# B spread by bf16 matmuls, conv_w spread by matmul, x and out laid out by partition, own x_dbl ahead of near

## The chip, the cores and the metric

The kernel runs on all 8 cores of one Trainium2 chip, as one program. The metric is the device time of the slowest core in microseconds, as a median of several runs. Names of the engines here: TensorE (PE; its weight loads are PEld), VectorE (DVE), ScalarE (ACT), GpSimd (POOL) and SyncE (SP, which issues transfers).

## The reference

One layer: the normalised x goes through a Mamba block (projection, causal convolution of four taps, a recurrence over 16 states for each of 256 channels) and through a mixture of experts; both are added to x. x is 2 x 2048 x 128. The parts that the change touches are these.

```python
def _layernorm(x, axis=-1, eps=1e-05):
    m = jnp.mean(x, axis=axis, keepdims=True)
    v = jnp.var(x, axis=axis, keepdims=True)
    return (x - m) / jnp.sqrt(v + eps)
...
            xz = jnp.einsum('bld,ed->ble', x, W_in)
            u, z = jnp.split(xz, 2, axis=-1)
...
            u_c = jax.nn.silu(u_c)
            x_dbl = jnp.einsum('bld,ed->ble', u_c, W_x)
            dt_r, Bm, Cm = jnp.split(x_dbl, [DT_RANK, DT_RANK + D_STATE], axis=-1)
            dt = jax.nn.softplus(jnp.einsum('blr,dr->bld', dt_r, W_dt) + b_dt)
            A = -jnp.exp(A_log)
            def step(h, inp):
                dt_t, u_t, B_t, C_t = inp
                dA = jnp.exp(dt_t[..., None] * A)
                h = dA * h + (dt_t * u_t)[..., None] * B_t[:, None, :]
                y_t = jnp.einsum('bds,bs->bd', h, C_t)
                return (h, y_t)
...
            y = y + u_c * D
            y = y * jax.nn.silu(z)
            out = jnp.einsum('bld,ed->ble', y, W_out)
...
    xn = _layernorm(x, axis=-1)
    x = x + _L0_attn_ref(xn, ...) + _L0_ffn_ref(xn, ...)
```

## The kernel before

Each core computes 512 tokens of one sequence (its own part, `OWN`). A recurrence needs the state that enters this part, so each core also computes, without any exchange, the tokens in front of it as far as they matter: `NEAR` (112 tokens) and `DEEPER` (488 more). How far a state reaches back is the table `WIN`. If the data need more than that, a flag is set and every engine branches into code for the earlier parts (`where_asked`, `earlier_*`, lines 305 to 451). With this data the flag is zero and the branch jumps over it, once for the near states (r = 0, ahead of the loop) and once for the deep ones (r = 1, in step 20).

Every engine has its own stream of instructions, written out by hand, and waits on semaphores. The order of work is the order of the code, with the tables `PE_AT`, `ACT_AT`, `DVE_AT` and `POOL_AT` that say at which of the 32 steps of the loop a side job runs.

The start, up to the loop: SP loads x (tiles 4 and 5, tiles 6 to 8, then tiles 0 to 3 as x_deep), half of conv_w spread over the partitions, and the late weights. ScalarE's queue loads `early` (identity and w_u, later chan and w_x) and the other half of conv_w. VectorE takes mean and variance (L816, L819), POOL the inverse deviation (L537, L539), VectorE normalises (L824), TensorE transposes (L1060). The convolution of channel half 0 is done by TensorE from weights w_u times conv_w (L909, L629 for the other half; matmuls in L1064), that of half 1 by VectorE (L920, L923) from u before the convolution (`raw`), and the near part of half 0 by POOL (L549, L553). Silu gives u (L685 to L691). Both z products and their silus follow (L1123, L694). x_dbl of the near part and of the own part are matmuls (L1073), copied to SBUF by VectorE (L935, L953) and then written by SP to DRAM (`BC_rows`, L477, L479), from where they come back spread over 128 partitions: B_near (L484), B_all (L495, eight states of room, two a transfer) and C_all (L501, four states, two a transfer). dt is a matmul (L1081) and a softplus of three parts (L942, L701 and L703, L946), dtu is dt times u (L969). VectorE sums dt over the windows (`part_sum`, `window_sums`, L864 to L889), which needs the negated A from POOL (L569); from that TensorE and VectorE make the flag (L1098, L895).

The loop has 32 steps k, two channel halves h for each of 16 states. Per step ScalarE makes the decay (L720), VectorE bu = dtu times B (L982) and the scan over the 512 tokens (L1001), POOL hc = scan times C (L661), and TensorE adds hc into y (`state_sum`, L1177). dtu and bu are held in PSUM, four banks in all, the B rows in SBUF:

```python
                dve.tensor_tensor(bu[h][:, :], dtu[h][:, :], B_all[:, n % B_SLOTS, :], ALU.mult).then_inc(S["bu_done"], 1)
```

After the last step the gate by silu(z) (L1048), the output product (L1242), the sum with x (L1053) and the store in two halves (L525) follow.

## Time and profile before

| | us |
|---|---|
| median of 3 runs | 133.72 (133.61 to 134.03) |
| span of the profiled execution, core 3, the slowest | 132.8 |
| spans of the eight cores | 123.5 to 132.8 |
| VectorE busy | 102.8 |
| TensorE busy | 100.4 |
| POOL busy | 68.1 |
| ScalarE busy | 57.2 |
| bytes moved by DMA | 12.58 MB |

The span goes from the first to the last instruction of a core. Busy times are shares of one execution; no engine is busy throughout, and what counts is which wait ended last at each place. Line numbers are those of the kernel before.

### The profile page before, as it was taken

The page shows a single profiled execution, that of the slowest core. Times are in us where ns is not written, and L with a number is a line of the kernel's source. Part 1 is how long each engine was busy: PE and PEld are TensorE (multiplying, and loading weights), DVE is VectorE, ACT ScalarE, POOL GpSimd, SP SyncE. Part 2 cuts the span into 40 slices and gives each one's busy share as a digit, 9 for nine tenths or more (in the row PEclk, how much of TensorE's full clock was granted, in tenths as well). Part 3 has the DMA queues.
Part 4 walks back from the last instruction along what each step waited for, and adds up shares of the span by engine and source line. Part 5 has one row for each costly group of instructions (what it writes and reads, how often), then busy time and mean ns, then how long its engine had stood idle before and what let it go on. Part 6 is the DMA issues. An engine that isn't in the chain of part 4 may idle for free.

```text
span 132.8 us, 1069 instructions; the slowest of 8 cores (123.5 to 132.8 us)
## 1 busy us (share of the span) xinstructions
PE 100.4 (76%) x231; PEld 41.7 (31%) x231; DVE 102.8 (77%) x179; ACT 57.2 (43%) x109; POOL 68.1 (51%) x96
## 2 busy tenths in 40 slices
PE   6700899999999759799974099518979508999991
PEld 3200633433553212143311043104212103656561
DVE  0204678768419939999999999999399999999942
ACT  1200235669889900869950007991996000000000
POOL 1201186951301980894672498649995025776400
PEclk9996589886688866875888758885555755788888
DMA  4996100005624999849999930049105000500002
GB/s 101 84 254 216 53 0 0 2 20 70 172 102 138 126 180 311 219 52 108 82 131 186 313 145 0 0 105 157 59 2 158 0 0 0 157 6 0 0 0 79
DMA packets 9432, 12.58 MB, mean 95 GB/s; under 512 B 2235, under 2 KB 4754, under 8 KB 9418
## 3 DMA queue, kind: packets, MB, share of 16 engines
q1 hardware_dynamic: 8968, 11.88, 40.8%
q10 hardware_dynamic: 450, 0.55, 3.4%
q14 instruction: 11, 0.09, 0.4%
q8 instruction: 3, 0.05, 0.2%
HBM read 12.09 MB, written 0.34 MB: 94 GB/s over the span
## 4 chain that ended last, share of the span: by engine, by line
PE 26%; issue 25%; DMA 23%; DVE 11%; POOL 10%; SPq 2%; POOLq 0%; DVEq 0%
DMA B_all<-BC_rows 14%; PE y L1177 11%; DMA x_tok<-x 8%; POOL hc L661 5%; POOL w_input L581 4%; DVE ring L1001 4%; DVE bu L982 3%; PE bu L1064 3%; PE bu L1073 2%; PE post_bank L1188 2%; PE pre_bank L1188 2%; DMA BC_rows<-x_dbl 1%; PE bu L1117 1%; SPq L484 1%; PE pre_bank L1242 1%
## 5 line engine op out<-in xcount | busy, mean ns | idle before, releaser
L1177 PE MATMUL y<-hc,early_s 128*128 128x512 f32 x64 | 47.1, 857 | 20.3 <-POOL hc L661 20.1
L661 POOL TENSOR_TENSOR hc<-ring,C_all 128x512 f32<-128x512 f32 x31 | 39.5, 1285 | 35.9 <-DVE ring L1001 27.1
L1001 DVE TENSOR_TENSOR_SCAN ring<-ring,w_decay,bu 128x512 f32<-128x512 f32 x32 | 39.3, 1257 | 0.0
L982 DVE TENSOR_TENSOR bu<-dtu,B_all 128x512 f32<-128x512 f32 x32 | 20.5, 684 | 8.9 <-issue 6.7
L1177 PEld LDWEIGHTS y<-hc,early_s 128*128 128x128 f32 x64 | 13.5, 249 | 43.0 <-POOL hc L661 37.7
L720 ACT ACTIVATE ring<-dt,early_s 128x512 f32<-128x512 f32 x32 | 20.8, 710 | 0.6 <-issue 0.5
L991 DVE TENSOR_TENSOR_SCAN w_decay<-w_decay,w_input 128x228 f32<-128x228 f32 (+3 forms) x8 | 12.1, 1552 | 0.0
L816 DVE BATCH_NORM_STATS2 bn<-x_tok 128x6 f32<-128x128 f32 x9 | 2.0, 279 | 11.0 <-DMA x_tok<-x 11.0
L712 ACT ACTIVATE w_decay<-dt,early_s 128x56 f32<-128x56 f32 (+7 forms) x32 | 10.2, 400 | 0.0
L581 POOL TENSOR_TENSOR w_input<-w_dtu,B_deep 128x264 f32<-128x264 f32 (+4 forms) x5 | 7.4, 1487 | 0.0
L588 POOL TENSOR_TENSOR w_input<-w_dtu,B_near 128x224 f32<-128x224 f32 (+2 forms) x6 | 4.6, 794 | 4.1 <-DMA B_near<-BC_rows 4.1
L537 POOL TENSOR_SCALAR var_eps<-mv 128x2 f32<-128x2 f32 (+2 forms) x3 | 0.6, 195 | 11.4 <-DVE mv L819 11.4
L768 ACT ACTIVATE hid<-post_bank,early_s 128x512 f32<-128x512 f32 x2 | 1.4, 687 | 11.4 <-PE post_bank L1211 11.4
L1060 PE MATMUL y<-early_s,x_tok 128*128 128x128 f32 x1 | 0.4, 444 | 7.4 <-DVE xn_own L824 7.4
L1064 PE MATMUL post_bank<-xnT,w_conv 128*128 128x488 f32 x8 | 5.8, 868 | 0.0
L1104 PE MATMUL bu<-gates_c 128*88 128x352 f32 x10 | 4.7, 632 | 1.2 <-POOL gates_c L530 1.2
L881 DVE TENSOR_TENSOR win_sum<-win_sum 128x2 f32<-128x2 f32 x7 | 4.9, 698 | 0.2
L673 ACT ACTIVATE xnT<-y 128x256 f32<-128x256 f32 x1 | 0.4, 384 | 9.8 <-PE y L1060 9.8
L1064 PE MATMUL pre_bank<-xnT,w_conv 128*128 128x488 f32 x8 | 4.3, 686 | 0.0
L549 POOL TENSOR_SCALAR e_rows_sb<-soft,early_s 128x112 f32<-128x112 f32 x4 | 2.6, 655 | 3.0 <-ACT soft L677 3.0
L573 POOL TENSOR_TENSOR w_dtu<-dt,u 128x224 f32<-128x224 f32 (+1 forms) x2 | 2.9, 1447 | 1.6 <-DVE dt L946 1.6
L1064 PE MATMUL bu<-xnT,w_conv 128*128 128x512 f32 x8 | 3.6, 594 | 0.0
(167 smaller groups left out, 141.6 us busy)
## 6 DMA issues: line engine op xcount, KB each, us to landing
B_all<-BC_rows SPq DMA_DIRECT2D x8, 512.0 KB, 11.4
C_all<-BC_rows SPq DMA_DIRECT2D x8, 512.0 KB, 6.7
...
```

What stands on the lines that cost most here:

```text
L581: pool.tensor_tensor(w_input[:, :, AT[s] + 1:AT[s] + 1 + WIN[s]], w_dtu[:, :, win], b.broadcast_to([P, DC, WIN[s]]), ALU.mult).then_inc(S[ ...
L661: pool.tensor_tensor(hc[:, k % HC_SLOTS, :], ring[:, k % RING, :], C_all[:, n % C_SLOTS, :], ALU.mult).then_inc(S["hc_done"], 1)
L712: ins = act.activation(window(w_decay, h, s), dt[:, h, OWN0 - WIN[s]:OWN0], ACT.Exp, scale=A[:, h * NS + s:h * NS + s + 1])
L720: act.activation(ring[:, k % RING, :], dt[:, h, OWN], ACT.Exp, scale=A[:, h * NS + s:h * NS + s + 1]).then_inc(S["dA_done"], 1)
L881: dve.tensor_tensor(win_sum[:, :, s], win_sum[:, :, s], win_sum[:, :, before], ALU.add).then_inc(S["sum_whole"], 1)
L982: dve.tensor_tensor(bu[h][:, :], dtu[h][:, :], B_all[:, n % B_SLOTS, :], ALU.mult).then_inc(S["bu_done"], 1)
L991: dve.tensor_tensor_scan(w_decay[:, h, ahead:last], w_decay[:, h, ahead:last], w_input[:, h, ahead:last], 0.0, ALU.mult, ALU.add).then_inc ...
L1001: dve.tensor_tensor_scan(ring[:, k % RING, :], ring[:, k % RING, :], bu[h][:, :], enters, ALU.mult, ALU.add).then_inc(S["h_done"], 1)
L1064: return pe.matmul(dst, w_conv[:, k, h * P:(h + 1) * P], xnT[:, cols.start - HALO + k:cols.stop - HALO + k], start=(k == 0), stop=(k == KC ...
L1104: pe.matmul(bu[0][0:GK, 0:TT * GK], gates_c[:, 0, :], gates_c[:, :, :].rearrange("p n g -> p (n g)"), start=True, stop=True)
L1177: pe.matmul(y[k % DC][:, :], ident, hc[:, k % HC_SLOTS, :], start=False, stop=False, skip_group_check=True).then_inc(S["hc_used"], 1)
L1188: pe.matmul(o, hid[:, e, tok], w2_s[:, e, :], start=(n % (TT // HALVES) == 0 and e == 0), stop=False, skip_group_check=True)
```

## The change

Five things change together.

1. B is not written to DRAM and spread by transfers any more. The weights W_x are laid out so that x_dbl has 112 rows: B in rows 0 to 15, C in 16 to 31, the rank rows of dt from 32, and B again from 64 and from 96. POOL makes three bf16 parts of B (high, middle, low, whose sum is B exactly), and TensorE spreads state n over 128 partitions by one bf16 matmul with `pick_bf`, a table of ones that ScalarE makes. The result lies in PSUM, in a bank that alternates; dtu moves to SBUF and bu takes the place of the B bank for half 1. B for the states 0 and 1 is spread ahead of the loop, state n+2 at step 2n.
2. conv_w comes as one row of 4 KB and is spread by two matmuls with a row of ones; VectorE multiplies both halves with w_u from PSUM. POOL's four products go. There is one warm-up matmul less.
3. x and out are laid out in DRAM so that each partition reads one run.
4. x_dbl and dt of the own part come ahead of those of the near part; dtu of half 1 and the flag's reduce come behind the window sums. Both z products go behind the branch, to banks shared with other jobs, and their silus to ScalarE's step 6.
5. The second x transfer and chan must have landed before SP issues x_deep and the late weights. The cast of expert_rows moves from VectorE to POOL.

```diff
...
+DT0, MID0, LOW0 = 32, 64, 96
+NX = LOW0 + NS
...
-WARM_UP = 5
+WARM_UP = 4
...
-NEAR_ITEMS = ["raw_near", "raw", "conv0", "z0", "z1", "x_dbl_near", "dt_near", "x_dbl", "dt0", "dt1"]
-PRE_ITEMS = ["conv1", "dt0", "ffn1", "ffn3", "gate1", "gate3"]
-POST_ITEMS = ["conv0", "x_dbl", "dt1", "ffn0", "ffn2", "shared", "gatesT", "gate0", "gate2"]
+NEAR_ITEMS = ["raw_near", "raw", "conv0", "x_dbl", "x_dbl_near", "dt0", "dt_near", "dt1"]
+PRE_ITEMS = ["conv1", "z1", "dt0", "ffn1", "ffn3", "gate1", "gate3"]
+POST_ITEMS = ["conv0", "z0", "x_dbl", "dt1", "ffn0", "ffn2", "shared", "gatesT", "gate0", "gate2"]
...
+        B_parts = sb("B_parts", [NX, T], BF16)
+        pick_bf = sb("pick_bf", [NX, NS, P], BF16)
...
+        def B_bank(n):
+
+            return input_banks[3 - n % 2]
+
+        def bu_bank(n, h):
+
+            return input_banks[1 - n % 2] if h == 0 else B_bank(n)
...
-        x_rows = x.rearrange("(n p) d -> p n d", p=P)
-        out_rows = out.rearrange("(n p) d -> p n d", p=P)
+        x_rows = x.rearrange("p (n d) -> p n d", d=DM)
+        out_rows = out.rearrange("p (n d) -> p n d", d=DM)
...
+            sp.wait_ge(S["chan_in"], 16)
+            sp.wait_ge(S["x_near_in1"], 16)
             x_tiles(DEEP_TILES, "x_deep_in")
-            load(conv_w_all[:, KCONV * P:], conv_w[:, KCONV * P:].broadcast_to([P, KCONV * P]), "conv_w_in1")
...
-            def spread_B(j):
-                n, slot = PAIR * j, PAIR * j % B_SLOTS
-                if n >= B_SLOTS:
-
-                    sp.wait_ge(S["bu_done"], DC * (n - B_SLOTS + PAIR))
-                sp.dma_start(B_all[:, slot:slot + PAIR, :], BC_rows[n:n + PAIR, OWN].rearrange("(a n) t -> a n t", a=1).broadcast_to([P, PAIR, T])).then_inc(B_in[slot // PAIR], 16)
...
+            sp.wait_ge(S["x_dbl_done"], 1)
+            sp.dma_start(BC_rows[NS:2 * NS, OWN], x_dbl[NS:2 * NS, OWN]).then_inc(S["C_rows_out"], 16)
+            sp.wait_ge(S["x_dbl_near_done"], 1)
+            sp.dma_start(BC_rows[0:NS, NEAR], x_dbl[0:NS, NEAR]).then_inc(S["near_rows_out"], 16)
+            sp.wait_ge(S["near_rows_out"], 16)
+            spread_B_near(slice(0, len(GROUPS[0])), "B_near_in0")
+            sp.wait_ge(S["C_rows_out"], 16)
             spread_C(0)
...
+            pool.wait_ge(S["consts"], N_CONSTS - 2)
+            pool.wait_ge(S["rstd_done"], 3)
+            pool.wait_ge(S["late_in"], 16 * N_LATE)
+            pool.tensor_copy(expert_bf[GP:GK, :], expert_rows).then_inc(S["expert_done"], 1)
+            pool.wait_ge(S["expert_done"], 1)
+
+            pool.wait_ge(S["x_dbl_done"], 1)
+            pool.tensor_copy(B_parts[:, :], x_dbl[:, OWN]).then_inc(S["B_high"], 1)
+            pool.wait_ge(S["B_high"], 1)
+            pool.tensor_tensor(B_rest[MID0:NX, :], x_dbl[MID0:NX, OWN], B_parts[MID0:NX, :], ALU.subtract).then_inc(S["B_cut"], 1)
+            pool.wait_ge(S["B_cut"], 1)
+            pool.tensor_copy(B_parts[MID0:NX, :], B_rest[MID0:NX, :]).then_inc(S["B_mid"], 1)
+            pool.wait_ge(S["B_mid"], 1)
+            pool.tensor_tensor(B_parts[LOW0:NX, :], B_rest[LOW0:NX, :], B_parts[LOW0:NX, :], ALU.subtract).then_inc(S["B_low"], 1)
+
+            pool.wait_ge(S["B_low"], 1)
...
-            for k in range(KCONV):
-                pool.tensor_tensor(w_conv[:, k, P:], w_u_s[:, P:], conv_w_all[:, (KCONV + k) * P:(KCONV + k + 1) * P],
-                                   ALU.mult).then_inc(S["upper_conv_w_done"], 1)
...
+            act.dma_start(conv_w_row[:, :], conv_w).then_inc(S["conv_w_in"], 16)
             act.dma_start(early_s[:, 0:first], early[:, 0:first]).then_inc(S["weights_in"], 16)
-            act.dma_start(conv_w_all[:, 0:KCONV * P], conv_w[:, 0:KCONV * P].broadcast_to([P, KCONV * P])).then_inc(S["conv_w_in0"], 16)
...
+            act.activation(pick_bf[:, :, :], pick[0:NX, :].rearrange("p (n a) -> p n a", a=1).broadcast_to([NX, NS, P]),
+                           ACT.Copy).then_inc(S["pick_done"], 1)
...
-                act.activation(zs[:, h, :], (post_bank, pre_bank)[h][:, :], ACT.Silu).then_inc(S["zs_done"], 1)
...
+            softplus_log(soft[:, 0, :], 1)
+            softplus_log(soft_near[:, :, :], 2)
+            softplus_log(soft[:, 1, :], 3)
...
+                for h in range(DC):
+                    bank, filled, drained, n = place("z%d" % h)
+                    act.wait_ge(filled, n)
+                    act.activation(zs[:, h, :], bank[:, :], ACT.Silu).then_inc(drained, 1)
...
+            dve.wait_ge(S["weights_in"], 16)
+            for h in range(DC):
+                dve.wait_ge(S["conv_w_spread"], h + 1)
+                dve.tensor_tensor(w_conv[:, :, h * P:(h + 1) * P],
+                                  w_u_s[:, h * P:(h + 1) * P].rearrange("p (a n) -> p a n", a=1).broadcast_to([P, KCONV, P]),
+                                  (input_banks[1], pre_bank)[h][:, :].rearrange("p (k n) -> p k n", k=KCONV),
+                                  ALU.mult).then_inc(S["conv_w_done"], 1)
+                norm((range(4, 6), range(6, TILES))[h], h + 1)
...
+            own_dt(0)
+            softplus(dt[:, :, NEAR], near_v, soft_near[:, :, :], 2, "dt_near_done")
+            dve.wait_ge(S["dt_near_done"], 1)
+            for n in range(NEAR_GROUPS):
                 part_sum(0, n)
...
+            own_dt(1)
+            set_flag(0)
...
-                dve.tensor_tensor(bu[h][:, :], dtu[h][:, :], B_all[:, n % B_SLOTS, :], ALU.mult).then_inc(S["bu_done"], 1)
+                if h == 0:
+                    dve.wait_ge(S["B_spread"], n + 1)
+                if n == 1 and h == 0:
+                    dve.wait_ge(S["deep_xnT_done"], 1)
+                if n > 1:
+                    dve.wait_ge(S["h_done"], k - 2 * DC + 1)
...
+                pe.matmul((input_banks[1], pre_bank)[h][:, :], ones_row[:, :], conv_w_row[:, h * KCONV * P:(h + 1) * KCONV * P],
+                          start=True, stop=True).then_inc(S["conv_w_spread"], 1)
...
+            def spread_B(n):
+                if n > 1:
+                    pe.wait_ge(S["h_done"], DC * (n - 1))
+                pe.matmul(B_bank(n)[:, :], pick_bf[:, n, :], B_parts[:, :], start=True, stop=True).then_inc(S["B_spread"], 1)
+
+            pe.wait_ge(S["raw_copied"], 2)
+            pe.wait_ge(S["pick_done"], 1)
+            pe.wait_ge(S["B_low"], 1)
+            spread_B(0)
+            spread_B(1)
...
+            def z_proj(h):
+                bank, filled, drained, n = place("z%d" % h)
+                pe.wait_ge(drained, n - 1)
+                pe.matmul(bank[:, :], w_z_s[:, h * P:(h + 1) * P], xnT[:, OWN], start=True, stop=True).then_inc(filled, 1)
+
+            pe.wait_ge(S["late_in"], 16 * N_LATE)
+            z_proj(0)
+            z_proj(1)
...
+                if k % DC == 0 and k // DC + 2 < NS:
+                    spread_B(k // DC + 2)
```

On POOL, between the last inverse deviation and the branch, there stands before:

```order
L559 MEMSET w_decay 128x2x4 x2
L559 MEMSET w_decay 128x2x3
L561 MEMSET w_decay 128x2 x5
L559 MEMSET w_input 128x2x4 x2
L559 MEMSET w_input 128x2x3
L561 MEMSET w_input 128x2 x5
L562 MEMSET gates 128x4
L563 IOTA number 128x32
L567 TENSOR_SCALAR diag_D<-early_s 128x128 x2
L569 TENSOR_SCALAR early_s<-early_s 128x32
L573 TENSOR_TENSOR w_dtu<-dt,u 128x2x112
```

and now, from the last of the w_input memsets on:

```order
L562 MEMSET w_input 128x2 x5
L567 CAST expert_bf<-ygT 24x512
L571 CAST B_parts<-x_dbl 112x512
L573 TENSOR_TENSOR e_rows_sb<-x_dbl,B_parts 48x512
L575 CAST B_parts<-e_rows_sb 48x512
L577 TENSOR_TENSOR B_parts<-e_rows_sb,B_parts 16x512
L580 MEMSET gates 128x4
L581 IOTA number 128x32
L585 TENSOR_SCALAR diag_D<-early_s 128x128 x2
L587 TENSOR_SCALAR early_s<-early_s 128x32
L591 TENSOR_TENSOR w_dtu<-dt,u 128x2x112
```

Five instructions stand in the middle, and diag_D and the negation of A (the one named early_s) are behind them.

On TensorE, from behind the branch to the first state sums (y<-hc), there stands before:

```order
L1162 MATMUL y<-late_s,xnT 128x8 x4
L1064 MATMUL pre_bank<-xnT,w_conv 128x488 x4
L1170 MATMUL y<-u,diag_D 128x512 x2
L1177 MATMUL y<-hc,early_s 128x512 x3
L1073 MATMUL post_bank<-u,early_s 41x488 x2
L1177 MATMUL y<-hc,early_s 128x512 x2
```

and now:

```order
L1186 MATMUL y<-late_s,xnT 128x8 x4
L1081 MATMUL pre_bank<-xnT,w_conv 128x488 x4
L1193 MATMUL post_bank<-xnT,late_s 128x512
L1193 MATMUL pre_bank<-xnT,late_s 128x512
L1203 MATMUL y<-u,diag_D 128x512 x2
L1165 MATMUL input<-B_parts,pick_bf 128x512
L1210 MATMUL y<-hc,early_s 128x512 x2
L1165 MATMUL input<-B_parts,pick_bf 128x512
L1210 MATMUL y<-hc,early_s 128x512
L1090 MATMUL post_bank<-u,early_s 112x488 x2
L1210 MATMUL y<-hc,early_s 128x512
L1165 MATMUL input<-B_parts,pick_bf 128x512
```

The two z products (late_s) stand ahead of diag_D, and a spread of B (pick_bf) ahead of every second state sum.

## Rows read from the trace of the kernel before

**Rows 1.** The chain that ended last, in order of time: start us, us, what.
```profile
1.23 10.48 DMA x_tok<-x
...
29.49 6.66 DMA B_all<-BC_rows
...
38.06 11.51 DMA B_all<-BC_rows
...
110.17 3.66 PE y L1177 x4
...
124.66 3.25 PE y L1177 x6
```

**Rows 2.** The timeline of VectorE: start us, us, instruction, idle before and releaser.
```profile
13.89 0.86 DVE L824 TENSOR_SCALAR xn_own<-x_tok,mv,rstd 128x128 f32<-128x128 f32 x3 [0.77 <-POOL rstd L539]
...
26.99 0.74 DVE L953 TENSOR_SCALAR x_dbl<-bu,early_s 41x512 f32<-41x512 f32 x1 [0.41 <-PE bu L1073]
...
33.08 0.17 DVE L895 TENSOR_REDUCE flag<-y 1x1 int32<-1x22 f32 x1
...
33.88 0.70 DVE L969 TENSOR_TENSOR dtu<-dt,u 128x512 f32<-128x512 f32 x1
39.21 1.30 DVE L982 TENSOR_TENSOR bu<-dtu,B_all 128x512 f32<-128x512 f32 x2 [4.63 <-issue]
...
49.59 1.30 DVE L982 TENSOR_TENSOR bu<-dtu,B_all 128x512 f32<-128x512 f32 x2 [2.15 <-DMA B_all<-BC_rows]
...
95.56 1.30 DVE L982 TENSOR_TENSOR bu<-dtu,B_all 128x512 f32<-128x512 f32 x2 [2.08 <-issue]
...
125.32 0.69 DVE L1044 TENSOR_TENSOR hc<-ring,C_all 128x512 f32<-128x512 f32 x1
```

**Rows 3.** The timeline of VectorE on core 7, whose span is 123.5 us.
```profile
7.20 0.68 DVE L816 BATCH_NORM_STATS2 bn<-x_tok 128x6 f32<-128x128 f32 x3 [2.46 <-DMA x_tok<-x]
...
36.67 1.30 DVE L982 TENSOR_TENSOR bu<-dtu,B_all 128x512 f32<-128x512 f32 x2 [7.56 <-issue]
```

**Rows 4.** Busy time by stretch: length, five engines, PEclk, DMA share, GB/s last.
```profile
6.60:9.90 3.30, 0.00 (x0) 0.00 (x0) 0.00 (x0) 0.00 (x0) 0.00 (x0) 1.00 1.01 248
```

**Rows 5.** The timeline of TensorE, the second z product.
```profile
22.18 1.23 PE L1123 MATMUL pre_bank<-xnT,late_s 128*128 128x512 f32 x2
```

**Rows 6.** The timeline of ScalarE: the silu of conv0, and an activation of 976 columns.
```profile
21.46 0.69 ACT L687 ACTIVATE u<-bu,early_s 128x512 f32<-128x512 f32 x1 [2.56 <-PE bu L1064]
...
59.60 1.02 ACT L739 ACTIVATE soft<-soft 128x976 f32<-128x976 f32 x1
```

**Rows 7.** Groups of POOL's instructions by form (busy us, mean ns), then its timeline.
```profile
L661 POOL TENSOR_TENSOR hc<-ring,C_all 128x512 f32<-128x512 f32 x31 | 39.5, 1285 | 35.9 <-DVE ring L1001 27.1 <-DMA C_all<-BC_rows 4.4 <-issue 4.3
...
L605 POOL CAST split<-gates 128x32 bf16<-128x32 f32 x1 | 0.2, 209 | 0.1
...
23.18 1.04 POOL L539 TENSOR_TENSOR rstd<-var_eps,minus_half 128x4 f32<-128x4 f32 x1
...
24.92 1.27 POOL L567 TENSOR_SCALAR diag_D<-early_s 128x128 f32<-128x128 f32 x2
26.27 0.29 POOL L569 TENSOR_SCALAR early_s<-early_s 128x32 f32<-128x32 f32 x1
```

**Rows 8.** Timelines in the loop: a state sum, a bu of VectorE, a bf16 matmul.
```profile
52.87 1.34 PE L1177 MATMUL y<-hc,early_s 128*128 128x512 f32 x2
...
57.90 1.28 DVE L982 TENSOR_TENSOR bu<-dtu,B_all 128x512 f32<-128x512 f32 x2
...
102.66 0.60 PE L1227 MATMUL post_bank<-gates_bf,expert_bf 24*128 24x512 bf16 x1
```

**Rows 9.** The timeline of SP's queue: the first and the last of the late loads.
```profile
2.81 3.85 SPq L460 DMA_DIRECT2D late_s<-late  x1
...
11.00 0.51 SPq L460 DMA_DIRECT2D w_sh_s<-w_sh  x1
```

**Rows 10.** The page's slices: the granted TensorE clock in tenths, 3.32 us a digit.
```profile
PEclk9996589886688866875888758885555755788888
```

206 lines of the change are left out of this document (87 added, 119 removed).

## The prediction

> **What bounds the kernel now.** I read the cores' spans first: the time is that of the slowest core, here core 3 with a span of 132.8 us, so 0.9 us of the 133.72 us median lie around the span. Then the chain that ended last on it, in order of time [rows 1]. Its longest pieces are three transfers (x, 10.48 us; the first pair of B rows, 6.66; the second, 11.51) and, from 110.17 us on, TensorE without a gap. Then VectorE's instructions [rows 2]; the products bu are numbered from 0, two to a state, so bu4 opens the third state. The last normalisation ends at 14.75 us, x_dbl of the own part at 27.73, the second dtu at 34.58, the first bu starts at 39.21. From there the recurrence keeps VectorE busy to 126.0 us; it waits 2.15 us for B at 49.59 and once more 2.08 us at 95.56.
>
> Two rows keep the B transfers from being taken at face value. The wait of 4.63 us before the first bu is put to "issue", not to B: the first B rows had landed at 36.15 (29.49 + 6.66, rows 1), and VectorE started 3.06 us after that. It stands just behind the branch on the flag. On core 7 the same wait is 7.56 us [rows 3]. The branch, not B, ends the start. B costs only the 2.15 us.
>
> **The change, part by part.** All against core 3; N is the end of the last normalisation, 14.75 us now.
>
> 1. x, conv_w, order of loads. The three tiles of x land at 11.71 us now. The 512 KB of spread conv_w (two loads of 256 KB) leave, and x_deep and late wait behind x and chan. In front of x there remain 128 + 192 + 192 KB and a chan pack grown from 84 to about 163 KB, some 680 KB in all. A full stretch moves 248 GB/s [rows 4], which makes 2.7 us; from a start near 1.8 us (an estimate, x was issued at 0.72 and its first part landed by 4.02) and half a microsecond of landing, x is there at 5.2 us. Core 7 bounds it from above: 7.20 us with all of today's traffic [rows 3]. The step from x to N is 3.04 us now (14.75 - 11.71), which makes 8.25. Two w_conv products from PSUM (about 0.7 each, as dtu's 0.70 in rows 2) now stand among the normalisations, and they wait for two TensorE matmuls behind four warm-up matmuls. Five warm-ups end at 5.83 on core 3, so four and the two spreads end near 6.8, or near 8.5 where the clock rises late. That adds 0 to 2.5 us; I take 0.75. **N = 9.0 us**, range 8.3 to 11, a gain of 5.75.
>
> 2. From N to x_dbl. Today 12.98 us (27.73 - 14.75). The two z products (1.23 us for the second, so some 2.3 for both [rows 5]) leave this stretch, and the near x_dbl and dt products (the 112-column ones) go behind the own x_dbl. The copy of the pick table on ScalarE, 2048 elements a row, costs about 2.1 us (976 cost 1.02, rows 6). It fits into ScalarE's wait of 2.56 us ahead of the silu of conv0 [rows 6], with 0.4 us to spare; if the clock is up, conv0 is earlier and up to 1 us of it shows. What ends last is POOL's taps and VectorE's, then silu of u, x_dbl's second half and its copy: N + 9.5, so **18.5 us**, against 27.73.
>
> 3. POOL. Its last deviation needs VectorE's statistics and ends at 24.22 now, N + 9.5, so at 18.5. From there to the negated A it needs 2.34 us now (to 26.56) [rows 7]. The new chain goes in after the memsets (0.5): cast of expert_rows, cast to B high, subtract, cast, subtract. A two-input product of 512 columns takes 1.28 us [rows 7]. A cast of 512 is not in the trace. Its bounds: 32 columns cost 0.21 and TENSOR_SCALAR of 128 costs 0.64 (1.27 for two) [rows 7], so between 0.6 and 2.1 us; I take 1.1, just under the product, whose work per element is nearest. Three casts and two subtractions make 5.86, with hops 6.1, and B is ready at 25.1. Behind it, and this is the cost that the diff hides, stand iota, diag_D and the negation of A, 1.85 us. **A is ready at 27.0 us**, later than today, though x_dbl came 9 us earlier. The cast of expert_rows also waits for the late loads. SP issues them from 2.81 to 11.51 us now [rows 9]; behind x and chan they begin some 3.5 us later, so they end near 15 and land near 17, 2 us before POOL asks (at 19.0). Were they to land at 20, all of this would move by 1 us.
>
> The Trainium skill (GPSIMD Engine Reference, Engine selection) says that two-input elementwise work is about twice slower on GpSimd, and that one-input work runs roughly at line rate. The trace agrees on the first (1.28 us against 0.70 for the same size [rows 2, 7]). By the second a cast would take about 0.7 us, an estimate from that page and from VectorE's row, and the kernel would end 1.2 us below my time.
>
> 4. VectorE up to the branch. window_sums(0) waits for A: 27.0 + 0.8 = 27.8, then own_dt(1), two operations of 0.70: 29.2, then the flag's reduce (0.17), which now stands behind both; today it ran at 33.08, before the second dtu. TensorE has its flag matmul in time (B at 25.1, two spreads 0.8, two taps 1.8: 27.7). Flag at **29.35 us**, against 33.25. From the flag's end to the first bu it is 5.96 us now. The traffic of B_near and C will be about over by then, where today B, B_near and C were all in flight. The same stall is 2.08 us at the second branch, 4.63 here, 7.56 on core 7 [rows 2, 3]. I take 0.8 off 5.96, so **bu0 at 34.5**, a gain of 4.7 (range 1.5 to 7). The Trainium skill (Runtime: NRT & Kernel Launch, Instruction fetch mechanics) says that a taken branch breaks the sequential prefetch and makes the engine fetch the target by DMA. By that rule the stall stays, however B arrives.
>
> 5. The wait of 2.15 us at bu4 goes: **-2.15**. bu4 then stands at 34.5 + 8.2 (49.59 - 2.15 - 39.21 = 8.23) = 42.7 [rows 2].
>
> 6. TensorE now delivers B. Today B runs eight states ahead, in SBUF; then it is two ahead, in TensorE's order: B of state j+2 is issued after the state sum 2j-1. Before the loop TensorE has logits, conv1, and now both z products, which wait for ScalarE's silus of conv0 and conv1. I count: branch at 31, logits 1.0, conv1 4.3, silus to 37.6, z0 and z1 to 39.8, diag_D to 42, spread 42.4. bu4 needs it at 42.7. So 0.3 us of slack there, and 1 to 2 at states 3 to 5 (today the state sum 3 ends at 54.21 and bu8 starts at 57.90, 3.7 us [rows 8]; the spread and z's lag eat most of that). I book **+0.7**, range 0 to 3. A spread costs at most the 0.60 us of the bf16 matmul in rows 8, likely 0.4.
>
> 7. The tail. From 110.17 TensorE is the chain. Three of its spreads (states 13 to 15) fall in there, 0.4 each, and the first waits for scan 23 (VectorE 0.35 us later than hc 22). Less the 0.55 us that VectorE's pace hides: **+1.0**, range 0.3 to 1.6. On the cores with the full clock it is near 0.
>
> Free: the layout of x and out, the near order, and z's silus (2 x 0.6 us on ScalarE, with the waits some 2 us; it runs about 6 us ahead of the scans there, and past that they would be late one for one).
>
> Sum: -4.7 - 2.15 + 0.7 + 1.0 = -5.15. Span 127.65, time **128.5 us**.
>
> **The rivals.**
> - *POOL's casts and the branch both come cheap.* Casts at 0.6 give 1.5 us back, and the stretch from the flag to bu0 takes 3.5 us instead of 5.2, so 3.2 us less. Time 125.3. For it: emptier queues. Against: TensorE is then late with state 2 (step 6) and holds bu4 near 42.
> - *B late in the first states.* TensorE's background work between the spreads (the far x_dbl, dt, ffn) makes VectorE wait in four or five states, 0.6 us each: about 131. For it: slack of 3.7 us now with only 0.4 us of spread to put in.
> - *TensorE at its lower clock through the loop* (the slower side). A state sum takes 1.08 us late in the tail (3.25 for three) and 1.83 at 110.17 (3.66 for two) [rows 1], where the granted clock, 8 tenths elsewhere, has just been 5 [rows 10]. At the lower level (1.2 GHz) a state costs 2 x 1.83 + 0.5 = 4.2 us of TensorE against VectorE's 3.6 (an estimate: the 8.23 us of step 5 are two states and a window scan of about 1.1). Today the lag is absorbed, because B does not pass TensorE. With B tied to TensorE each such state would cost 0.6 us; from nine states on the gain is gone, and all sixteen, with the tail at this level too (ten state sums at 0.75 more), give 141. For it: the loop has slices at 5 tenths all along [rows 10]. Against: the longest of them, ahead of 110.17, follows TensorE's longest wait, and a TensorE that is the bound doesn't wait.
> - *x comes no earlier than on core 7*, because early's larger pack takes its place: N = 10.3, time 129.8.
> - *The flag decides alone.* If the branch stall grows to core 7's 7.56 us, bu0 comes at 37.4: 131.4.
>
> **How the numbers follow.** Forecast 0.50 (127 to 130), both cheap 0.18, B late or stall long or x late 0.24, lower clock 0.05, and 0.03 that gains and losses cancel. The range 125.0 to 132.0 leaves out what lies beyond both cheap cases, and the last two. A measurement of this kernel tells 0.3% from no change. Faster by over 0.3% (below 133.3): 0.92. Within 0.3%: 0.03. Slower (above 134.1): 0.05.
>
> **What would show it.** x's statistics for tiles 6 to 8 start near 5.2 us (step 1); the last normalisation ends near 9; x_dbl of the own part ends near 18.5; POOL's casts of 512 columns near 1.1 us and A's negation near 27 (step 3); bu0 near 34.5 behind an "issue" wait of some 4 us (step 4); no wait for B by DMA, and few for TensorE's (step 6); state sums without a gap at the end, broken by spreads of 0.4 (step 7). Wrong would be: a cast of 2 us, an x at 7 or later, or many waits of bu for TensorE.

## The result and the profile after

The changed kernel takes 127.76 us (median of 4 runs, 127.02 to 129.06); the kernel before took 133.88 us beside it (133.61 to 134.38). The ratio is 0.954, 95% interval 0.948 to 0.960. A second series of the same kernel gave 128.33 us and 0.951 (0.942 to 0.960). The forecast was 128.5 us, 0.7 off. The steps that made it were further off: the trace shows a start that hardly moved in the mean of the cores, and a loop that lost 3 to 5 us on six cores, which nobody had asked of it. Some executions of every kernel fall into a slower state, among them the profiled ones of the changed kernel and of `again`; in the table below "all" is the median with them and "fast" the one without them (127.22 and 127.25 us for these two series), with the number of executions in brackets, and the times in the text behind it are the fast ones.

The profile is of core 5, span 127.3 us; the other cores have 123.2 to 125.6. Core 5 is later than they from the last normalisation on (11.4 us against 9.1 to 10.2), so the table below has the means of all eight. First VectorE's timeline, the answer to [rows 2] (start us, us, instruction, idle before and what ended it).

```profile
5.30 0.68 DVE L831 BATCH_NORM_STATS2 bn<-x_tok 128x6 f32<-128x128 f32 x3 [1.26 <-DMA x_tok<-x]
...
8.28 0.69 DVE L920 TENSOR_TENSOR w_conv<-early_s,input 128x512 f32<-128x512 f32 x1 [2.08 <-PE input L1125]
...
10.51 0.85 DVE L839 TENSOR_SCALAR xn_own<-x_tok,mv,rstd 128x128 f32<-128x128 f32 x3
...
22.27 0.75 DVE L948 TENSOR_SCALAR x_dbl<-input,early_s 112x512 f32<-112x512 f32 x1 [2.84 <-PE input L1090]
...
23.23 3.84 DVE L839 TENSOR_SCALAR x_tok<-x_tok,mv,rstd 128x128 f32<-128x128 f32 x4
...
34.90 0.17 DVE L910 TENSOR_REDUCE flag<-y 1x1 int32<-1x22 f32 x1 [0.49 <-PE y L1115]
39.61 1.29 DVE L997 TENSOR_TENSOR input<-dtu,input 128x512 f32<-128x512 f32 x2 [4.54 <-issue]
...
48.74 1.29 DVE L997 TENSOR_TENSOR input<-dtu,input 128x512 f32<-128x512 f32 x2 [0.89 <-PE input L1165]
```

x is there at 5.3 us, and x_dbl is copied by 23.0, 4.7 us earlier than in [rows 2]. But the flag runs at 34.90, against 33.08 before (31.0 to 32.9 on the other seven cores). Between the two stands a group of four normalisations, of the deep tiles of x, that takes 3.84 us. The flag's reduce itself waits 0.49 us for TensorE. The first bu starts at 39.61 behind the same kind of "issue" wait. The wait for B by DMA at bu4 is gone; 0.89 us for TensorE stands in its place on this core alone.

POOL's timeline on the same core, with the casts that [rows 7] could only bound. Each of VectorE's four normalisations ends 0.08 us behind the end of one of the four operations from 23.15 on: at 23.94, 25.17, 25.84 and 27.07, against 23.86, 25.09, 25.76 and 26.99.

```profile
21.46 0.60 POOL L567 CAST expert_bf<-ygT 24x512 bf16<-24x512 f32 x1
23.15 0.71 POOL L571 CAST B_parts<-x_dbl 112x512 bf16<-112x512 f32 x1 [1.08 <-DVE x_dbl L948]
23.94 1.15 POOL L573 TENSOR_TENSOR e_rows_sb<-x_dbl,B_parts 48x512 f32<-48x512 f32 x1
25.15 0.61 POOL L575 CAST B_parts<-e_rows_sb 48x512 bf16<-48x512 f32 x1
25.84 1.15 POOL L577 TENSOR_TENSOR B_parts<-e_rows_sb,B_parts 16x512 bf16<-16x512 f32 x1
...
28.64 0.29 POOL L587 TENSOR_SCALAR early_s<-early_s 128x32 f32<-128x32 f32 x1
```

Then the page: the granted clock in slices, the traffic, and the groups of POOL's hc and of TensorE's spreads of B.

```profile
PEclk9999999985699959999999998555995555899999
...
DMA packets 5930, 7.91 MB, mean 62 GB/s; under 512 B 2076, under 2 KB 3443, under 8 KB 5916
...
q14 instruction: 11, 0.09, 0.2%
...
L673 POOL TENSOR_TENSOR hc<-ring,C_all 128x512 f32<-128x512 f32 x31 | 41.8, 1365 | 30.7 <-DVE ring L1016 30.6
...
L1165 PE MATMUL input<-B_parts,pick_bf 112*128 112x512 bf16 x16 | 7.1, 457 | 14.3 <-DVE ring L1016 13.7
```

A spread costs 0.46 us of TensorE, 7.1 us in all. In [rows 7] hc waited 4.4 us for C and 4.3 on issue; now it waits for VectorE alone. One more thing differs there that the list of changes leaves out: the constant C_SLOTS went from 4 to 8, so SBUF now has room for the C rows of eight states and not of four.

The places that matter, read from the timelines of all eight cores of each run. "Flag" is the end of the flag's reduce, "bu0" and "bu4" are starts, all three means of eight; the loop runs from bu4 to VectorE's last instruction; a stall is the time from the end of a branch to VectorE's next instruction. The kernel before took 133.07 us beside `again`, norm_first, traffic and front_only, 133.50 beside hold_c, hold_nf, no_branch and old_layout, and 133.59 beside front_pad, best, nb_spread and after_pad.

```
             all us      fast us     flag  bu0   bu4   loop        1st stall  2nd stall
before       133.88 (4)              32.2  38.7  47.4  76.4-81.2   3.9-7.2    0.2-3.0
changed      127.76 (4)  127.22 (3)  32.4  37.7  46.0  76.2-76.3   3.4-4.7    0.2
again        128.33 (4)  127.25 (2)  32.8  38.0  46.2  76.3        3.3-4.8    0.2
norm_first   127.75 (4)  127.75 (4)  30.8  37.8  46.0  76.2-76.3   4.6-7.0    0.2
traffic      130.09 (4)  130.09 (4)  32.1  39.5  47.6  76.2-76.3   4.4-8.0    0.2
front_only   129.55 (4)  128.92 (1)  26.9  34.6  45.4  76.6-78.0   4.6-7.1    1.8-2.9
front_pad    130.03 (6)  129.80 (4)  27.5  35.0  46.4  76.6-78.5   4.2-6.7    0.2
hold_c       127.53 (4)  127.53 (4)  32.4  37.6  45.7  76.2-76.3   3.2-5.6    0.2
hold_nf      126.30 (4)  126.27 (3)  31.3  36.3  44.5  76.2-76.3   3.4-4.7    0.2
best         126.25 (5)  126.25 (5)  30.9  35.9  44.0  76.2-76.3   3.2-5.1    0.2
old_layout   128.16 (4)  128.16 (4)  32.4  38.6  46.8  76.2-76.3   4.1-6.4    0.2
no_branch    128.58 (4)  128.58 (4)  32.3  32.3  45.0  76.7-77.7   none       2.8-3.8
nb_spread    125.66 (5)  125.66 (5)  32.1  32.1  40.2  78.2-80.9   none       2.8-4.7
after_pad    128.01 (5)  128.01 (5)  32.0  37.1  45.4  76.4-76.5   2.9-5.3    2.0-2.5
```

In means, bu4 comes 1.4 us earlier than before, and the loop is 3.2 us shorter (79.5 to 76.3).

### The profile page after: what moved, and what is told of

It is laid out like the page before. It is cut to its first block, busy times and chain, and to the rows that moved or that the text cites. A ratio compares the mean times of both kernels' runs of the same rounds, so it can differ in the third digit from the quotient of the medians.

```text
span 127.3 us, 1107 instructions; the slowest of 8 cores (123.2 to 127.3 us)
## 1 busy us (share of the span) xinstructions
PE 96.7 (76%) x249; PEld 41.8 (33%) x249; DVE 103.6 (81%) x176; ACT 58.9 (46%) x110; POOL 74.0 (58%) x98
## 4 chain that ended last, share of the span: by engine, by line
PE 27%; DVE 25%; issue 21%; POOL 13%; ACT 10%; ACTq 1%; DVEq 0%; POOLq 0%
POOL hc L673 13%; DVE ring L1016 7%; PE input L1121 4%; DVE input L997 4%; PE input L1081 4%; ACT ring L733 3%; DVE x_tok L839 3%; PE y L1210 3%; PE post_bank L1081 3%; PE y L1203 2%; DVE win_sum L896 2%; PE input L1125 2%; ACT w_decay L725 2%; DVE w_decay L1006 2%; PE input L1090 2%
## 5 line engine op out<-in xcount | busy, mean ns | idle before, releaser
L673 POOL TENSOR_TENSOR hc<-ring,C_all 128x512 f32<-128x512 f32 x31 | 41.8, 1365 | 30.7 <-DVE ring L1016 30.6
L1210 PE MATMUL y<-hc,early_s 128*128 128x512 f32 x64 | 39.5, 714 | 3.7 <-POOL hc L673 3.6
L1016 DVE TENSOR_TENSOR_SCAN ring<-ring,w_decay,input 128x512 f32<-128x512 f32 x32 | 39.4, 1258 | 0.5 <-ACT ring L733 0.5
L997 DVE TENSOR_TENSOR input<-dtu,input 128x512 f32<-128x512 f32 x32 | 20.4, 680 | 5.4 <-issue 4.5
L1165 PE MATMUL input<-B_parts,pick_bf 112*128 112x512 bf16 x16 | 7.1, 457 | 14.3 <-DVE ring L1016 13.7
L1210 PEld LDWEIGHTS y<-hc,early_s 128*128 128x128 f32 x64 | 12.9, 221 | 14.8 <-POOL hc L673 10.0
L725 ACT ACTIVATE w_decay<-dt,early_s 128x56 f32<-128x56 f32 (+7 forms) x32 | 10.1, 400 | 0.0
L1165 PEld LDWEIGHTS input<-B_parts,pick_bf 112*128 112x128 bf16 x16 | 1.7, 108 | 22.9 <-DVE ring L1016 21.0
L1121 PE MATMUL input<-gates_c 128*88 128x352 f32 x8 | 5.0, 806 | 1.2 <-POOL gates_c L530 1.2
L1081 PE MATMUL input<-xnT,w_conv 128*128 128x512 f32 x8 | 5.0, 783 | 0.0
L839 DVE TENSOR_SCALAR x_tok<-x_tok,mv,rstd 128x128 f32<-128x128 f32 x5 | 4.2, 883 | 0.0
L712 ACT ACTIVATE soft<-soft 128x512 f32<-128x512 f32 x2 | 1.2, 621 | 5.1 <-DVE soft L955 5.1
```

The source lines that it names most:

```text
L673: pool.tensor_tensor(hc[:, k % HC_SLOTS, :], ring[:, k % RING, :], C_all[:, n % C_SLOTS, :], ALU.mult).then_inc(S["hc_done"], 1)
L725: ins = act.activation(window(w_decay, h, s), dt[:, h, OWN0 - WIN[s]:OWN0], ACT.Exp, scale=A[:, h * NS + s:h * NS + s + 1])
L839: dve.tensor_scalar(normed(n), x_tok[:, n, :], mv[:, n, 0:1], rstd[:, n:n + 1], ALU.subtract, ALU.mult).then_inc(S["normed"], 1)
L997: dve.tensor_tensor(bu_bank(n, h)[:, :], dtu[:, h, :], B_bank(n)[:, :], ALU.mult).then_inc(S["bu_done"], 1)
L1016: dve.tensor_tensor_scan(ring[:, k % RING, :], ring[:, k % RING, :], bu_bank(k // DC, h)[:, :], enters, ALU.mult, ALU.add).then_inc(S["h_d ...
L1081: return pe.matmul(dst, w_conv[:, k, h * P:(h + 1) * P], xnT[:, cols.start - HALO + k:cols.stop - HALO + k], start=(k == 0), stop=(k == KC ...
```

## The experiments

**again: the changed kernel once more.**

> The changed kernel without an edit, to see it on an undisturbed core and to have a time beside those of the other runs. Expected: 127.2 us (0.95 of the kernel before), the first bu near 37 to 38.5 on every core, and 76.2 to 76.3 us from bu4 to the last instruction on all eight, where the kernel before shows 76.4 to 81.2. If the even loop was chance of one execution, one core or more is over 78.

As expected: 127.25 us, and the loop takes 76.3 us on all eight cores again, as it does in six of the other runs. It is no chance. The first bu spreads wider than forecast, 35.8 to 40.9 us.

**front_only: the half that concerns x and conv_w, on the kernel before.**

```
-            load(conv_w_all[:, KCONV * P:], conv_w[:, KCONV * P:].broadcast_to([P, KCONV * P]), "conv_w_in1")
+            sp.wait_ge(S["chan_in"], 16)
+            sp.wait_ge(S["x_near_in1"], 16)
...
+                pe.matmul((dtu[1], pre_bank)[h][:, :], ones_row[:, :], conv_w_row[:, h * KCONV * P:(h + 1) * KCONV * P],
```

> The kernel before with the front half of the change alone: x and out by partition, conv_w by matmul from one row, the deep tiles of x and the late loads behind chan and x, four warm-ups. B goes through DRAM as before, and x_dbl, z and POOL stand as before. Theory: the start comes 4 to 5 us earlier (the last normalisation near 10 against 14.75), the loop keeps its 80 us, and the time is 129 to 130 us (0.965 to 0.975 of before). Rival, that B sets the pace and swallows an earlier start: 132 us or more. Rival, that the front is all of the gain: 127.5 us.

128.92 us, by the first theory (129 to 130): 4.2 of the 5.8 us that the changed kernel gained in this series (133.07 to 127.25) belong to this half. That is one execution; front_pad below, the same work with its code displaced, took 129.80 in four, 3.8 us under its kernel before. On core 7 (VectorE's timeline) the first bu comes far earlier than in the changed kernel, and bu4 gives it back to B:

```profile
33.17 1.30 DVE L979 TENSOR_TENSOR bu<-dtu,B_all 128x512 f32<-128x512 f32 x2 [5.84 <-issue]
...
44.31 1.30 DVE L979 TENSOR_TENSOR bu<-dtu,B_all 128x512 f32<-128x512 f32 x2 [2.90 <-DMA B_all<-BC_rows]
```

Its mean bu4 (45.4) is no later than that of the changed kernel (46.0). So what the B half adds, 1.7 us by this difference, comes from the loop, which here takes 76.6 to 78.0, and from cores that are more alike, not from bu4. The B half alone was not run, so this share holds only if the two halves add up. The theory was wrong in one thing: the loop did not keep its 80 us.

**traffic: B's transfers back, with nobody waiting.**

```
+                sp.dma_start(e_tile.rearrange("p (n t) -> p n t", n=PAIR), BC_rows[NS + n:NS + n + PAIR, OWN].rearrange("(a n) t -> a n t", a=1).broadcast_to([P, PAIR, T])).then_inc(S["extra_in"], 16)
```

> The changed kernel with eight transfers of 512 KB more (pairs of C rows spread to a tile that nobody reads), at the paces at which the kernel before moved B: the traffic of B back, and nothing that waits for it. Theory A, the loop is 4 us shorter than before because the DMA traffic is gone, whose transfers slowed the branch's code, C or SBUF's ports: the loop from bu4 to the end takes 78 to 81 us on some cores again, and the time rises by 2 to 4 us. Theory B, the gain comes from other things (the second branch's place, the clock, the waits for B themselves): the loop stays at 76.3 and the time rises by under 0.7 us. The first bu rises by 0 to 2 us in either.

The time is 2.8 us above that of `again` (127.25), as theory A said, but not where it said. The loop stays at 76.2 to 76.3 us on every core, so traffic as such does not slow it: theory A falls. This holds although SP waits for each extra transfer, which puts the third and fourth pair of C rows 7 to 18 us later than in the changed kernel. The flag is where it was, and bu0 is 1.8 us later in the mean: what the trace shows of the rise is the first stall. VectorE on core 7:

```profile
31.81 0.17 DVE L922 TENSOR_REDUCE flag<-y 1x1 int32<-1x22 f32 x1 [1.76 <-PE y L1127]
41.04 1.29 DVE L1009 TENSOR_TENSOR input<-dtu,input 128x512 f32<-128x512 f32 x2 [9.07 <-issue]
```

**norm_first: the deep normalisation ahead of x_dbl.**

```
             norm_stats(DEEP_TILES, len(NEAR_TILES))
+            norm(DEEP_TILES, 3)
...
-            norm(DEEP_TILES, 3)
```

> The changed kernel with the normalisation of the four deep tiles on VectorE ahead of the copies of x_dbl instead of behind them. Theory: those four operations take 3.84 us on the slowest core, against 1.17 us before, because POOL casts and subtracts at the same time, and the abs of the soft waits stand behind them. Ahead of x_dbl, where VectorE waits and POOL sets to zero only, they cost 1.2 us and lie in idle time, so dtu1, the flag and the first bu come 1.5 to 3 us earlier, 1.2 to 2.3% off the time. Rival: POOL's chain to the negated A ends last in any case (A at 28.9 in the changed kernel), and then no more than 0.5 us is won. Second rival: the x_dbl copy waits for them and all is 0.5 us later.

The four operations take 1.54 us here instead of 2.8 to 3.9 beside POOL's chain, and the flag comes 1.6 us earlier. The first bu does not move (37.8 against 37.7). VectorE, core 3 and then core 2:

```profile
18.57 1.54 DVE L839 TENSOR_SCALAR x_tok<-x_tok,mv,rstd 128x128 f32<-128x128 f32 x4 [1.44 <-POOL rstd L540]
...
31.14 0.17 DVE L910 TENSOR_REDUCE flag<-y 1x1 int32<-1x22 f32 x1 [0.91 <-PE y L1115]
39.05 1.29 DVE L997 TENSOR_TENSOR input<-dtu,input 128x512 f32<-128x512 f32 x2 [7.74 <-issue]
```

The stall grew by what the flag had won, and the time is 127.75 us, no better. By its size this is the first rival (no more than 0.5 us won), but not by its reason: the flag did come earlier, and the branch took it back. It raised the question of what ends the stall.

**hold_c and hold_nf: transfers held back until the first bu.**

In hold_c, ahead of the third pair of C rows:

```
+                if j == 2:
+                    sp.wait_ge(S["bu_done"], 1)
```

In hold_nf, ahead of the second, with the deep normalisation placed as in norm_first:

```
+            where_asked(sp, 0, earlier_sp)
+            sp.wait_ge(S["bu_done"], 1)
             spread_C(1)
-            where_asked(sp, 0, earlier_sp)
```

> The changed kernel, the third and fourth pair of C rows (512 KB each) held back on SP until the first bu has run; today SP issues both in the same moment in which the engines take the branch on the flag. Theory A, the stall behind the branch is the fetch of the code, queued behind the spreads in flight: without these two the first bu comes 1.5 to 3.5 us earlier (34 to 36 instead of 37 to 39 us), and the time falls by as much, to 124.5 to 126.5 us. Theory B, the stall is a fixed price of the branch, whatever the queues hold: the first bu stays at 37 to 39, and the time at 127.8. C is not late in either: the fifth state's hc is due at 55 us and the rows are there by 45.

> As the run before it, and the second pair of C rows held back too, so that 1.5 MB wait for the first bu instead of 1 MB, and the normalisation of the deep tiles ahead of x_dbl as in the run norm_first, which brought the flag 1 us forward and the first bu not at all. Theory A, the spreads in flight set the end of the stall: now the 1 us of the flag counts as well, the first bu at 33 to 34.5 us, the time 123.5 to 125 us. Theory B, a fixed end: no gain over the changed kernel. Danger to both: the second pair lands 5 to 6 us after its issue, at 40, and is asked for at 45; if it is later, POOL waits for it.

Holding back 1 MB (hold_c) left the first bu at 37.6 and the time at 127.53: no gain that can be told. With 1.5 MB held and the earlier flag (hold_nf) the first bu comes at 36.3 and the time is 126.27 us, ratio 0.947 (0.941 to 0.953). Against norm_first, which differs only in what is held, that is 1.5 us for both. VectorE, core 3:

```profile
30.93 0.17 DVE L911 TENSOR_REDUCE flag<-y 1x1 int32<-1x22 f32 x1 [0.92 <-PE y L1116]
35.85 1.29 DVE L998 TENSOR_TENSOR input<-dtu,input 128x512 f32<-128x512 f32 x2 [4.75 <-issue]
```

So both theories hold half. No run has a first stall under 2.9 us; that this is a fixed price is not shown, as no run had the queues empty. On top comes what the transfers in flight add: with the flag near 31 it is 4.6 to 7.0 us with all four pairs of C issued (norm_first), 3.4 to 4.7 with one. The forecast of 33 to 34.5 for the first bu missed by 2 us. Packets of instructions move in the stall: from 36.1 to 39.5 us on core 5 of the changed kernel, between VectorE's branch and its first bu, the DMA queues show beside C's rows

```profile
q14 instruction: 3, 0.02, 3.3%
q8 instruction: 1, 0.02, 2.4%
```

**no_branch and nb_spread: what the stall hides.**

```
-                        where_asked(dve, 0, earlier_dve)
+                        dve.wait_ge(S["flag_set"], 1)
```

> The changed kernel without the first branch on all five engines: each waits for the flag as before but neither reads it nor branches, so the work of the earlier part, which these data don't ask for, is left out. Theory A and B agree that the stall of 3.4 to 4.7 us behind the branch and the 1.1 us of reading the flag go: first bu near 33 us, unless something hidden behind the stall ends later, such as B's spread or the decays. If it is hidden work, bu starts at 35 or more with a wait that the trace names. Time 123 to 124 us. It bounds what holding back transfers can give.

All five engines wait for the flag and none reads it, so the code that other data may need is left out. bu0 stands right behind the flag, at 32.3, 5.4 us earlier than in the changed kernel. The time is 128.58, not the 123 to 124 forecast but 1.3 us more than the changed kernel's. VectorE on core 2, and TensorE there:

```profile
33.05 1.29 DVE L997 TENSOR_TENSOR input<-dtu,input 128x512 f32<-128x512 f32 x2
...
46.00 1.29 DVE L997 TENSOR_TENSOR input<-dtu,input 128x512 f32<-128x512 f32 x2 [4.72 <-PE input L1165]
```
```profile
42.08 1.10 PE L1193 MATMUL post_bank<-xnT,late_s 128*128 128x512 f32 x2 [2.19 <-ACT u L762]
43.01 1.02 PE L1193 MATMUL pre_bank<-xnT,late_s 128*128 128x512 f32 x2
43.87 1.88 PE L1203 MATMUL y<-u,diag_D 128*128 128x512 f32 x4
45.59 0.38 PE L1165 MATMUL input<-B_parts,pick_bf 112*128 112x512 bf16 x1
```

The third state's B stands behind z, which waits 2.19 us for ScalarE, and diag_D. The expectation saw only the first bu and missed this, though the prediction's step 6 has it. nb_spread moves that one matmul ahead of z:

```
+            spread_B(2)
             pe.wait_ge(S["late_in"], 16 * N_LATE)
             z_proj(0)
...
-                if k % DC == 0 and k // DC + 2 < NS:
+                if k and k % DC == 0 and k // DC + 2 < NS:
```

> The run no_branch (first branch left out) with the spread of B for the third state issued on TensorE ahead of the two z products instead of behind z and diag_D. In no_branch the first bu came 5 us earlier but the fifth no earlier than in the changed kernel: 11.8 to 13.2 us behind the first instead of 8.2. Theory, TensorE's order held it: now the fifth stands 8.2 to 9 us behind the first, near 40.5 to 42 us, and the time falls by 3 us against no_branch, to 125.5 us. Rival, TensorE or ScalarE is late with something else (conv1, the silus, z itself, the first state sums, so that POOL's hc or the next spread is late): the gain is under 1 us.

bu4 now stands 8.2 us behind bu0, and the time is 125.66, 2.9 less than no_branch, where 3 was forecast. bu4 itself came 4.8 us earlier; the loop gave 2.1 of it back (77.0 to 79.1 in means). VectorE on core 3 shows what is late next, the fourth state's B, by 1.78 us:

```profile
39.87 1.26 DVE L997 TENSOR_TENSOR input<-dtu,input 128x512 f32<-128x512 f32 x2
...
45.48 1.29 DVE L997 TENSOR_TENSOR input<-dtu,input 128x512 f32<-128x512 f32 x2 [1.78 <-PE input L1165]
```

```
             e = E_SEMS[r]
+            if r == 0:
+                for _ in range(504):
+                    dve.wait_ge(S["flag_set"], 1)
```

> The run front_only again, with waits written into the branch bodies that these data never enter: enough for 4 instructions on VectorE and 7 on POOL. Nothing more is executed, but all code behind the first branch moves up by that, to the same counts as in the changed kernel (VectorE's second branch target is then its 587th instruction as there, not its 583rd; POOL's first target its 164th, not its 157th). Theory P, where the code of a branch target lies sets the stall: VectorE's second stall, 1.8 to 2.9 us on all eight cores of front_only, falls to 0.2, POOL's first of 6.6 to 8.7 us to 0.1, and the time from 129.6 to 127.5 to 128 us, level with the changed kernel. Rival T, less DMA traffic makes the branches cheap in the changed kernel: front_only's traffic is unchanged, so both stalls and 129.5 us stay.

> The changed kernel with 252 instructions (of waits) in the body of VectorE's first branch, which is never entered: the code behind it lies 252 places later. If the place counts by blocks of 128 or 256 instructions, that is as good as 4 places earlier, where front_only has its code. Theory P with such a block: VectorE's second stall goes from 0.2 to 1.8 to 3 us on all cores, and the time to 129.5 to 130.5 us. Rival T, traffic decides: 127.8 us and 0.2. If P holds with another block size, any value between may come, and the first stall may move too.

VectorE's timeline at that place: front_only and front_pad on core 7, the changed kernel and after_pad on core 3, one row each. The idle time in brackets is shorter than the stall, as VectorE is still busy with earlier work when it branches.

```profile
87.05 1.30 DVE L979 TENSOR_TENSOR bu<-dtu,B_all 128x512 f32<-128x512 f32 x2 [0.97 <-DVE ring L998]
```
```profile
89.29 1.26 DVE L985 TENSOR_TENSOR bu<-dtu,B_all 128x512 f32<-128x512 f32 x2
```
```profile
85.31 1.25 DVE L997 TENSOR_TENSOR input<-dtu,input 128x512 f32<-128x512 f32 x2
```
```profile
86.20 1.29 DVE L1000 TENSOR_TENSOR input<-dtu,input 128x512 f32<-128x512 f32 x2 [1.31 <-issue]
```

The stalls did as theory P says: 1.8 to 2.9 became 0.2 on all eight cores with 4 places, 0.2 became 2.0 to 2.5 on all eight with 252. So the place of the code can make or end VectorE's second stall with the traffic unchanged. It is not all: in the kernel before, with the code in one place, the stall is 0.2 us on cores 0, 3, 6 and 7 and 1.8 to 3.0 on the other four. Why is open. The times did not follow as forecast: 129.80 against 128.92 where 127.5 to 128 was expected, and 128.01 against 127.2, where 129.5 to 130.5 was. POOL's first stall did not follow either: 7.3 to 10.8 us on all eight cores of front_pad (6.6 to 8.7 on seven of front_only), where 0.1 was expected. In after_pad the stretch behind the branch takes the stall up: bu16 to bu24 is 26.6 us in the changed kernel and 26.8 here on core 3. A wait of 0.51 us for ScalarE's ring is gone, and the pair of long window scans behind it takes 6.60 us instead of 7.22. The whole loop is 0.2 us longer. So the second stall was hardly a part of the gain.

The Trainium skill (Runtime: NRT & Kernel Launch, Instruction fetch mechanics) says that code is fetched in blocks of 256 instructions, one ahead of the other, and that a taken branch to a target outside the two that are held makes the engine fetch it by DMA. The trace agrees so far as a shift by 252, four short of a block, acted like four places back, and as packets of instructions move in the stall.

**old_layout: x and out by rows again.**

```
-        x_rows = x.rearrange("p (n d) -> p n d", d=DM)
+        x_rows = x.rearrange("(n p) d -> p n d", p=P)
```

> The changed kernel with x and out laid out by rows as in the kernel before (512 bytes at a time in place of 1 to 1.5 KB). The prediction booked the layout at nothing: within 0.3 us of the changed kernel. Rival: the first x lands later by 0.5 to 1 us, as three times as many packets move it, and the store at the end takes 0.2 to 0.5 us longer, so 128.3 to 129 us.

128.16 us, 0.9 more than the changed kernel's 127.2, though the intervals of the ratios overlap (0.954 to 0.965 against 0.948 to 0.960): that the layout is free, as booked, is not shown. Tiles 6 to 8 of x come 0.6 us later on core 3 (6.18 against 5.60), and that hides behind conv_w's product; the last normalisation and the flag stand where they did. The end behind VectorE's last instruction is 0.1 us longer. The rest is in the first stall (bu0 at 38.6 against 37.7), and whether the layout or chance made it longer is open.

**best.** hold_nf with one warm-up less and the third spread ahead of z.

```
-WARM_UP = 4
+WARM_UP = 3
```

> A version meant to beat both: the run hold_nf (three pairs of C rows held back until the first bu, the deep normalisation ahead of x_dbl), three warm-ups instead of four, and the third state's spread of B ahead of the z products. Expected: warm-ups end 1.2 us earlier, so the last normalisation on the slow cores at 9 to 10.5 instead of 11.4, the first bu at 35 to 36.5 on all cores, the fifth 8.2 behind it. Time 125.3 to 126 us, against 126.3 for hold_nf. Rival: TensorE at its lower clock for longer with fewer warm-ups, spreads and conv at 1.9 us in place of 1.0, and then 126.5 or more.

126.25 us, ratio 0.945 (0.939 to 0.952), no better than hold_nf and above the 125.3 to 126 forecast. Both beat the kernel before by over 5%, and the changed kernel by 0.8% in the medians (126.25 and 126.27 against 127.22 and 127.25; the intervals of the ratios overlap). bu0 is at 35.1 to 36.8, close to the forecast, and bu4 8.2 us behind it. In hold_nf bu4 stood 8.2 to 8.4 behind, so TensorE had hardly been late with it there.

## Where the loop's time came from

The loop was long on exactly those cores of the kernel before where POOL came late to hc12, the first product with the fourth pair of C rows. Cores 0 to 5 show a gap of 4.3 to 6.6 us ahead of it and loops of 79.7 to 81.2; cores 6 and 7 show 1.0 and 0.6 and 76.5 and 76.4. In front_only, traffic and the changed kernel no core has a gap over 1.2. The kernel before, core 3: SP's queue, POOL, VectorE.

```profile
60.98 0.37 SPq L501 DMA_DIRECT2D C_all<-BC_rows  x1
```
```profile
74.78 1.26 POOL L661 TENSOR_TENSOR hc<-ring,C_all 128x512 f32<-128x512 f32 x1 [4.32 <-issue]
...
78.20 2.24 POOL L573 TENSOR_TENSOR w_dtu<-dt,u 128x976 f32<-128x976 f32 x1
```
```profile
76.97 4.71 DVE L881 TENSOR_TENSOR win_sum<-win_sum 128x2 f32<-128x2 f32 x5
```

The same in the changed kernel, core 3:

```profile
23.75 9.91 SPq L498 DMA_DIRECT2D C_all<-BC_rows  x3
```
```profile
71.29 2.90 DVE L896 TENSOR_TENSOR win_sum<-win_sum 128x2 f32<-128x2 f32 x5
```

SP issued that pair at 60.98, behind the deep B rows and a B pair that waits for bu, and as soon as POOL's eighth hc had freed its place (on this core at 60.95; C has room for four states there). In the changed kernel, with room for eight, all four pairs are out by 33.7, before the deep rows. The rows then took 13.7 us to land on core 3, at 74.66, right ahead of hc12; 13.7 to 14.8 on the six cores with the gap, 8.5 and 10.1 on cores 7 and 6, and 5.6 to 10.2 in front_only. POOL, 4.3 us late, then ran its long w_dtu product across VectorE's five sums of two elements each: 4.71 us instead of 2.90. On cores 0, 3, 4 and 5 the stretch from bu14 to bu16, in which such short operations stand, takes 10.7 to 11.1 us, against 8.4 in the changed kernel: 2.3 to 2.7 of their 3.5 to 4.7 us. On cores 1 and 2 it takes 8.3 to 8.6, and VectorE waited 2.0 us for ScalarE's ring later instead. That the late pair goes with the long loop holds on all eight cores; no run moved that pair or changed C's room alone, so whether its place in SP's queue, the room for four states or the late start of everything made it late stays open, as does what slowed its landing. front_only has the old order, the old room and no late pair, so the earlier start is enough for that part; its loops of 76.6 to 78.0 are still up to 1.7 us longer than the changed kernel's, and what took that away no run shows.

## Why the prediction was right, and where not

1. **x and N**: x at 5.2 forecast (its terms, 1.8, 2.7 and 0.5, add up to 5.0), 5.3 to 5.7 measured. N = 9.0 forecast, 9.1 to 10.2 on seven cores and 11.4 on core 5, where the spreads took 2.07 and 1.91 us. The term for w_conv (0.75 on top of 8.25) was up to 3.1 there, and 0.9 to 2.0 elsewhere.
2. **x_dbl**: N + 9.5 forecast, N + 10.1 to 11.6 measured, so 19.3 to 20.6 on seven cores against 18.5. pick on ScalarE took 1.90 us, hidden as said.
3. **POOL's casts**: mis-sized. 1.1 us booked, 0.60 to 0.71 measured: the lower bound. The line rate of the Trainium skill (GPSIMD Engine Reference, Engine selection), 0.7 us by the estimate in step 3, is what the trace shows. A was ready at 25.3 to 26.9 on seven cores against 27.0, since x_dbl's lateness ate the cheap casts.
4. **The flag and the branch**: the step that failed. A flag at 29.35 was forecast; it came at 31 to 33 on seven cores. The step has nothing for VectorE's norm of the deep tiles, which ran beside POOL's chain and took 2.8 to 3.9 us instead of 1.2. norm_first shows that for 1.6 us of the lateness. Two smaller terms are left there, on core 3: the window sums, booked at 0.8 us from A on, took 1.3, and the flag's matmul, said to be in time, kept the reduce waiting 0.40 us (2.4 and 0.88 in the changed kernel). And "I take 0.8 off 5.96" gave bu0 at 34.5; it came at 36.5 to 39.6. norm_first shows too that the flag alone would not have brought it: the stall grew by the same amount. Of the gain of 4.7 us booked here some 1.0 was there in means (38.7 to 37.7), 2.2 on core 3 (39.21 to 37.04).
5. **The wait for B at bu4** is gone. But front_only, with that wait on every core, has its bu4 no later: the branch's stall or B's transfer, one of the two always ended the start.
6. **TensorE in the loop**: +0.7 booked, 0 measured on seven cores and 0.89 on one. The count of slack (0.3 us at bu4, spread at 42.4) was sound: take the stall away and TensorE holds bu4 by 4.7 us (no_branch), move one matmul and it doesn't (nb_spread).
7. **The tail**: +1.0 booked, about -0.5 measured. The last stretch from the 29th bu to the end takes 11.9 us on all cores; it was 12.4 on core 3 before. POOL's hc ends last there, not TensorE. TensorE's timeline:

```profile
116.99 1.12 PE L1210 MATMUL y<-hc,early_s 128*128 128x512 f32 x2 [0.20 <-POOL hc L673]
...
120.52 1.98 PE L1210 MATMUL y<-hc,early_s 128*128 128x512 f32 x4 [0.43 <-POOL hc L673]
```

The last two state sums take 1.98 us, 0.99 each, against 1.08 in [rows 1]; the granted clock's last digits read 9 where [rows 10] has 8.

Against core 3 of before, the forecast put bu4 at 42.7 and the loop at 1.7 us more than its 80.9. The slowest core came out with bu4 at 48.7 and a loop of 76.3. The start was 6 us too hopeful (2 to 4 on the other cores) and the loop 6 too gloomy, and that the two cancelled is luck. None of the rivals had the loop getting shorter: I read the loop of one core as the recurrence's own pace, although core 7, whose rows were at hand, ran it in 76.4.
